# Delta rule of a hybrid layer: loop over heads written out, weight split and two products moved

## What was changed

The hardware loop over pairs of heads becomes straight code over all 64 steps (and two slots of run-in), with semaphores that count on instead of being cleared after each body; clear() clears ranges at once. The split of a head's weights is made in two parts, for the q, k, v columns and for the z columns, at places inside the slots (W0, W1). GpSimd multiplies the decay matrix by beta (EB) and the output by the gate (oz), over four units in one instruction; VectorE then makes one four-unit product for each half where it made four one-unit products of three factors (B and ga). The orders of all four engines change: among others, the convolution's three taps are spread over the slot, both halves of qs come before most of them, and the items of the inverse stand between other neighbours. What is computed stays the same.

```diff
 RING = 2
-STEPS_A_BODY = 2 * CHUNKS
+STEPS = NUM_K * CHUNKS
 
 LEAF = 32
 LOGG, NBETA, CUM, TAIL, WHOLE = range(5)
@@ -107,8 +107,13 @@
 
 def clear(nc, sems):
 
-    for s in sems:
-        nc.gpsimd.sem_clear(s)
+    nums = sorted(set(s.num for s in sems))
+    while nums:
+        n = 1
+        while n < len(nums) and nums[n] == nums[0] + n:
+            n += 1
+        nc.gpsimd.sem_clear(range(nums[0], nums[0] + n))
+        nums = nums[n:]
...
@@ -473,6 +478,16 @@
         if s.c != 2:
             M["qs_mm"].wait(eng, s.chain)
 
+    part = lambda half: slice(4 * P, WCOLS) if half else slice(0, 4 * P)
+
+    def split_hi(act, half):
+        nc.scalar.activation(wh[:, :, part(half)], wr[:, :, part(half)], ACT.Copy).then_inc(M["w_hi"].handle, 1)
+
+    def split_lo(pool, h, half):
+        M["w_hi"].wait(pool, h, half + 1)
+        nc.gpsimd.tensor_tensor(wl[:, :, part(half)], wr[:, :, part(half)], wh[:, :, part(half)].bitcast(F32), ALU.subtract
+                                ).then_inc(M["w_lo"].handle, 1)
+
     digit = lambda name, letter: name[0] == letter and name[1:].isdigit()
 
...
@@ -498,6 +513,8 @@
             m.then_inc(M["pm_mm"].handle, 1)
         elif name in ("z0", "z1"):
             h = int(name[1])
+            M["w_hi"].wait(pe, s.head, 2)
+            M["w_lo"].wait(pe, s.head, 2)
...
@@ -781,6 +798,13 @@
                 M["u_mm"].wait(act, s.k, N_AT + h + 1)
                 M["dl_mm"].wait(act, s.chain, h + 1)
                 nc.scalar.activation(u1[:, s.two, hs(h), :], b3(ybank[h]), ACT.Copy).then_inc(M["u_next"].handle, 1)
+        elif name in ("W0", "W1"):
+            half = int(name[1])
+            h = s.head if half else s.head + 1
+            if s.c == (0 if half else CHUNKS - 1) and 0 < h < NUM_K:
+                act.wait_ge(w_loaded, 16 * (h + 1))
+                M["pm_mm"].wait(act, s.k - half, USE["z1" if half else "v1"] + 1)
...
+            M["fact_ready"].wait(dve, s.head)
             y = cv[:, blk % 2, :, :]
             own = M["conv_own"]
-            for j in range(1, TAPS):
+            for j in (halves if len(halves) == 1 else range(1, TAPS)):
                 if j > 1:
                     own.wait(dve, s.k, (TAPS - 2) * blk + j - 1)
...
@@ -854,13 +878,10 @@
         elif name == "B":
             for h in halves:
                 M["kqm_ready"].wait(dve, s.k, h + 1)
-                M["et_ready"].wait(dve, s.k, h + 1)
-                M["bl_ready"].wait(dve, s.k - 1, h + 1)
-                M["fact_ready"].wait(dve, s.fact)
-                for u in range(HU * h, HU * h + HU):
-                    m = nc.vector.scalar_tensor_tensor(bn[:, u, :], kqm[:, u // 2, 0, :], fact(s.par, s.c, NBETA, u, u + 1),
-                                                       et[:, u, :], ALU.mult, ALU.mult)
-                m.then_inc(M["bn_ready"].handle, 1)
+                M["eb_ready"].wait(dve, s.k, h + 1)
+                mine = bn[:, hs(h), :].rearrange("p (b v) n -> p b v n", v=RATIO)
+                nc.vector.tensor_tensor(mine, mine, kqm[:, hb(h), 0, :].unsqueeze(2).broadcast_to([P, HB, RATIO, P]), ALU.mult
+                                        ).then_inc(M["bn_ready"].handle, 1)
         elif name == "S":
             seeds = core.merge[0].unsqueeze(1).broadcast_to([P, UNITS, LEAF])
...
@@ -945,11 +966,9 @@
             for h in halves:
                 M["ro_ready"].wait(dve, s.k, h + 1)
                 M["o_sum"].wait(dve, s.k, h + 1)
-                M["z_ready"].wait(dve, s.project, 2)
-                for u in range(HU * h, HU * h + HU):
-                    m = nc.vector.scalar_tensor_tensor(oo[:, u, :], oo[:, u, :], ro[:, u:u + 1],
-                                                       zg[:, s.ring, u // 2, u % 2 * P:(u % 2 + 1) * P], ALU.mult, ALU.mult)
-                m.then_inc(M["ga_ready"].handle, 1)
+                M["oz_ready"].wait(dve, s.k, h + 1)
+                nc.vector.tensor_tensor(oo[:, hs(h), :], qs[:, hs(h), :], wide(ro[:, hs(h)], HU), ALU.mult
+                                        ).then_inc(M["ga_ready"].handle, 1)
         elif name == "out":
             for h in halves:
...
                                         wide(fact(s.par, s.c, LOGG, HU * h, HU * h + HU), HU), ALU.mult
                                         ).then_inc(M["gm_ready"].handle, 1)
+        elif name == "EB":
+            for h in halves:
+                M["et_ready"].wait(pool, s.k, h + 1)
+                nc.gpsimd.tensor_tensor(gm[:, hs(h), :], et[:, hs(h), :],
+                                        wide(fact(s.par, s.c, NBETA, HU * h, HU * h + HU), HU), ALU.mult
+                                        ).then_inc(M["eb_ready"].handle, 1)
         elif name == "BH":
 
...
@@ -1026,6 +1051,19 @@
                 sh = st[:, hb(h), :, :].rearrange("p b v n -> p (b v) n")
                 nc.gpsimd.tensor_tensor(sh, sh, wide(fact(s.par, s.c, WHOLE, HU * h, HU * h + HU), HU), ALU.mult
                                         ).then_inc(M["s_scaled"].handle, 1)
+        elif name in ("W0", "W1"):
+            half = int(name[1])
+            h = s.head if half else s.head + 1
+            if s.c == (0 if half else CHUNKS - 1) and 0 < h < NUM_K:
+                M["pm_mm"].wait(pool, s.k - half, USE["z1" if half else "v1"] + 1)
+                split_lo(pool, h, half)
+        elif name == "oz":
+            for h in halves:
+                M["o_ready"].wait(pool, s.k, h + 1)
+                M["z_ready"].wait(pool, s.k, 2)
+                nc.gpsimd.tensor_tensor(qs[:, hs(h), :], oo[:, hs(h), :],
+                                        zg[:, s.ring, hb(h), :].rearrange("p b (v n) -> p (b v) n", v=RATIO), ALU.mult
+                                        ).then_inc(M["oz_ready"].handle, 1)
         elif name == "ro":
             for h in halves:
...
     ORDER = {engine: [item.split() for item in order.replace("\n", " ").split("|")] for engine, order in dict(
-        tensor="""c ks|p q|c qs.0|i D|i KK|p k|p v0|p v1|c qs.1|c dl.0|i E|c dl.1|i P0|c o.0|i T0|c o.1|i P1|
-            p sum|i T1|c s.0|i P2|c s.1|i T2|p z0|i P3|p kt|i T3|c gt.0|i P4|c gt.1|i T4|c out.0|i P5|i TR0|
-            c out.1|i T5|p z1|p kc|i TR1|i F|p vt0|p vt1|i N""",
-        vector="""c ks|c qs.0|p qc|i KK|i B|p kc_|c qs.1|p qg|c dl.0|i S|p kg|c dl.1|i V0|i P0|c o.0|c o.1|i V1|i P1|
-            p v0c|p sum|i V2|i P2|c s|i V3|i P3|c ga|i V4|i P4|p v0g|p v1c|i P5|p z0|p kt|p v1g|p z1|i F|c out""",
-        scalar="""p q|p q0|i D|p k|p k0|p qt|p kt_|p sqq|p v0|p v00|p sqk|i T0|c osq.0|i T1|p v1|c osq.1|i T2|
-            p v10|i T3|p v0t|c gt|i T4|p z0|p v1t|i TR0|i T5|p z1|i TR1|p kc|p vt0|p vt1|i N""",
-        gpsimd="""p q|i D0|p k|i BH.0|p v0|i BH.1|i BL.0|c ss|c d2.0|i BL.1|c d2.1|i PT.0|c ro.0|p v1|c ro.1|i PT.1|
-            p sum""").items()}
-
-    def slots(engine, stage, runs, extra, order):
-        for slot, run in enumerate(runs):
-            extra(engine, slot)
+        tensor="""c ks|p q|c qs|i D|i KK|p k|c dl.0|p v0|c dl.1|i E|c o.0|i P0|c o.1|i T0|p v1|i P1|c s.0|i T1|
+            c s.1|i P2|i T2|p sum|i P3|p z0|i T3|c gt.0|i P4|c gt.1|i T4|c out.0|i P5|i TR0|c out.1|i T5|
+            p kt|p z1|i TR1|i F|p kc|p vt0|p vt1|i N""",
+        vector="""c ks|c qs.0|p qc.1|c qs.1|p qc.2|p qc.3|i KK|i B|c dl.0|c dl.1|p qg|i S|i V0|c o.0|i P0|p kc_.1|c o.1|
+            i V1|i P1|p kc_.2|p kc_.3|c s.0|i V2|c s.1|i P2|p kg|p v0c.1|i V3|p sum|i P3|p v0c.2|p v0c.3|i V4|c ga.0|i P4|
+            c ga.1|p v0g|i P5|p z0|p v1c|p kt|p v1g|p z1|i F|c out""",
+        scalar="""p q|p q0|p W1|i D|p k|p k0|p qt|p v0|p sqq|i T0|c osq.0|i T1|p kt_|c osq.1|i T2|p sqk|p v00|p v1|p W0|i T3|
+            p v10|p v0t|p z0|c gt|i T4|i TR0|p v1t|i T5|p z1|i TR1|p kc|p vt0|p vt1|i N""",
+        gpsimd="""p q|i D0|p k|p v0|p W1|c ss|i EB|i BH.0|i BH.1|p v1|c d2|c oz.0|c ro.0|c oz.1|c ro.1|i BL|p sum|p W0|i PT""").items()}
+
+    def slots(engine, stage, extra, order):
+        for t in range(STEPS + 2):
+            extra(engine, t)
+            run = {strand: Step(t - back) for strand, back in (("p", 0), ("i", 1), ("c", 2)) if 0 <= t - back < STEPS}
             for strand, name in order:
                 if strand in run:
...
-    S = STEPS_A_BODY
-    clear(nc, [])
-    block_of([{"p": Step(0, 0, fact=0, weights=0)},
-              {"p": Step(1, 1, fact=0, weights=0), "i": Step(0, 0, fact=0, project=0)}], 0, first=True)
-    clear(nc, handles)
-
-    row_of = lambda n: n // CHUNKS - 1
-    weights_of = lambda k: (k - 2) // CHUNKS if k >= 2 else -1
-
-    def body(i, last=False):
-        total = S if last else S + 2
-        runs = []
-        for k in range(S):
-            run = {"c": Step(k, k, fact=row_of(k), project=k - 2, invert=k - 1, wo=row_of(k))}
-            if k + 1 < total:
-                run["i"] = Step(k + 1, k, fact=row_of(k + 1), project=k - 1, chain=k - 1)
-            if k + 2 < total:
```

(114 more changed lines are left out.)

89 lines of the change are left out of this document (removed).

## The program it belongs to

```python
qkvz = (x @ W_qkvz).reshape(B, S, 16, 2 * 128 + 2 * 2 * 128)   # 16 key heads, 32 value heads
q, k, v, z = ...                                              # 128, 128, 2 x 128, 2 x 128 columns a head
q, k, v = silu(causal_conv_4_taps(concat(q, k, v)))
q = l2norm(repeat(q, 2)) * 128 ** -0.5;  k = l2norm(repeat(k, 2))
g = -exp(A_log) * softplus(a + dt_bias);  beta = sigmoid(b)

def step(state, inp):                                          # over 512 tokens
    qt, kt, vt, gt, bt = inp
    state = state * exp(gt)
    delta = (vt - kt @ state) * bt
    state = state + outer(kt, delta)
    return state, qt @ state

core = core * rsqrt(mean(core * core) + EPS) * norm_weight * silu(z)
out = core.reshape(B, S, 4096) @ W_out
```

## The kernel as it stood

| | |
|---|---|
| time, median of 3 | 5112.02 us (5110.07 to 5112.17) |
| profiled execution | 5109.28 us, span 5107.6 us |
| mean granted TensorE clock | 0.885 of full speed |
| PE (TensorE matmul) busy | 4345.9 us, 85% |
| PEld (weight load, overlaps PE) busy | 3512.6 us, 69% |
| DVE (VectorE) busy | 3308.5 us, 65% |
| ACT (ScalarE) busy | 1936.2 us, 38% |
| POOL (GpSimd) busy | 1883.2 us, 37% |
| instructions | 115745 |
| instruction queues of the DMA | 6.13 MB and 1.46 MB |

### One profiled run, no edit

The page is one execution under the profiler, slowest core; times in us unless marked ns, Lnnn a source line. Parts: engine busy times, 40 slices in busy tenths (PEclk is TensorE's granted clock), DMA queues, the critical chain, the costliest instruction groups (busy, mean ns, idle before and its releaser), DMA issues. The chain is left out here.

```text
span 5107.6 us, 115745 instructions
## 1 busy us (share of the span) xinstructions
PE 4345.9 (85%) x46054; PEld 3512.6 (69%) x46054; DVE 3308.5 (65%) x6041; ACT 1936.2 (38%) x4093; POOL 1883.2 (37%) x2065
## 2 busy tenths in 40 slices
PE   4788888888888888888888888689998688699998
PEld 4677677677677677677677677577787344477777
DVE  3777777777777777777777778454555455354454
ACT  2444444444444444444444444222222233122222
POOL 1343444344354343444434434233332211133332
PEclk8888898888888888888888889699999789599999
DMA  1000000000000000000000000000000000000000
GB/s 37 4 10 8 4 10 8 4 10 8 4 10 8 4 10 8 4 10 8 4 10 2 10 2 2 30 17 26 26 15 17 1 1 1 30 27 16 27 15 17
DMA packets 20856, 59.67 MB, mean 12 GB/s; under 512 B 4176, under 2 KB 11216, under 8 KB 18128
## 3 DMA queue, kind: packets, MB, share of 16 engines
q1 hardware_dynamic: 20304, 52.09, 3.0%
HBM read 49.98 MB, written 2.10 MB: 10 GB/s over the span
## 5 line engine op out<-in xcount | busy, mean ns | idle before, releaser
L812 DVE SCALAR_TENSOR_TENSOR d_cv<-d_raw,d_tabk,d_cv 128x512 f32<-128x512 f32 x768 | 689.6, 898 | 85.8 <-ACT d_cv L720 67.7
L995 POOL TENSOR_TENSOR d_bh<-d_gm,cf 128x512 f16<-128x512 f32 x128 | 194.5, 1519 | 1117.2 <-DVE d_gm L861 1117.2
L1520 POOL TENSOR_TENSOR f_eil<-f_ea,f_eih 128x512 fp32r<-128x512 f32 x256 | 330.1, 1291 | 711.0 <-ACT f_eih L1489 711.0
L1580 DVE SCALAR_TENSOR_TENSOR f_ea<-f_eth,f_bank 128x512 f32<-128x512 f32 x256 | 176.2, 688 | 468.8 <-ACT f_eth L1503 468.8
L1503 ACT ACTIVATE f_eth<-f_bank 128x512 f32<-128x512 f32 x256 | 153.0, 598 | 794.5 <-PE f_bank L222 794.5
L222 PE MATMUL f_bank<-f_xh,f_guh 128*128 128x512 f32 x1024 | 415.4, 406 | 33.5 <-PEq L112 19.9
L222 PE MATMUL f_bank<-f_xl,f_guh 128*128 128x512 f32 x1024 | 407.0, 397 | 0.0
L222 PE MATMUL f_bank<-f_xh,f_gul 128*128 128x512 f32 x1024 | 403.9, 394 | 0.0
L222 PE MATMUL a_bank<-a_xh,a_wh 128*128 128x512 f32 x512 | 234.2, 457 | 140.6 <-issue 116.2
L1535 PE MATMUL f_bank<-f_dph,f_eih 128*128 128x256 f32 x1024 | 331.6, 324 | 13.7 <-POOL f_eil L1520 13.7
L710 ACT ACTIVATE d_raw<-a_bank 128x512 f32<-128x512 f32 x256 | 151.8, 593 | 425.0 <-PE a_bank L222 423.9
(11 more groups left out here) (305 smaller groups left out, 12321.3 us busy)
## 6 DMA issues: line engine op xcount, KB each, us to landing
f_gur<-in_gu SPq DMA_DIRECT2D x16, 1024.0 KB, 4.9
a_wr<-in_w SPq DMA_DIRECT2D x16, 768.0 KB, 4.2
f_dpr<-in_dp SPq DMA_DIRECT2D x16, 512.0 KB, 5.7
a_wor<-in_wout SPq DMA_DIRECT2D x16, 256.0 KB, 4.0
x<-in_x SPq DMA_DIRECT2D x1, 2048.0 KB, 8.4
f_sel<-in_sel SPq DMA_DIRECT2D x16, 128.0 KB, 2.1
out_x<-x SPq DMA_DIRECT2D x1, 2048.0 KB, 7.5
b_wr<-in_wqk SPq DMA_DIRECT2D x1, 1024.0 KB, 4.8
```

The costliest lines, as they stand in the source:

```text
L812: m = nc.vector.scalar_tensor_tensor(y, raw[:, blk, :, j:j + P], tap(s.par, blk, j), y, ALU.mult, ALU.add)
L995: nc.gpsimd.tensor_tensor(bh[:, hs(h), :], bn[:, hs(h), :], tile_of(core.ident, HU), ALU.add).then_inc(M["bh_ready"].handle, 1)
L1520: nc.gpsimd.tensor_tensor(il[:, g, :], a3[:, m % 2, :], ih[:, g, :].bitcast(F32), ALU.subtract).then_inc(M["il"].handle, 1)
L1580: nc.vector.scalar_tensor_tensor(a1[:, m % 2, :], th[:, m % 2, :], 1.0, bank[m % 2][:, :], ALU.add, ALU.mult).then_inc(M["a1"].handle, 1)
```

## On the chip

The edit cost 4.1% of the run time.

The kernel became slower: 5320.26 us (5316.18 to 5324.07, 4 runs) against 5111.05 us, ratio 1.0409 with a 95% interval of 1.0391 to 1.0427. The forecast was 4880 us.

What follows compares the result with a forecast made beforehand. TensorE, busy for 86% of the delta rule, was taken to set the end. The terms summed as 5112 - 130 - 35 - 150 + 80 = 4877, so 4880 us, range 4800 to 4980.

Steps and rivals of the forecast that it cites:

- the wait at the head of the projection: Projection at the head of a slot on TensorE: straight code and the moved split take back 130 of 139 us.
- 35 us for the clock: TensorE's granted clock, 0.52 and 0.71 after pauses: with some 20 pauses gone, 35 us were counted as gained.
- the product with the inverse: TensorE, L667: waits for qs behind three convolution taps on VectorE, 146 us over 64 steps; both halves now come before most.
- The instruction traffic: Instruction fetch: 7.6 MB for 115745 instructions was already that of every executed instruction, so no new fetch cost expected.
- the transposes of the gated output: TensorE, L692: waits for ga's four-factor loop, 99 us over 64 steps; ga becomes two wide products, perhaps 0.7 us each.
- the 150 us that were counted for the two waits: TensorE's waits at L667 and L692, 245 us together: 60% of them, 150 us, counted as gained.
- T2 directly behind P2 and the sums behind the squares of k: TensorE, middle of the inverse: new waits of about 1.2 us a step, 80 us in all, counted as a loss.
- The rival that I named for a slower kernel: GpSimd ahead of B, BH and transposes, engines slowing each other: inverse 4 us later, 256 us lost, about 5130; slower 0.07.

## Afterwards

### Why the prediction was wrong

The largest single cause of the loss is the place of the gate product on VectorE. The new order puts its two halves behind V4 (VectorE's transpose of the inverse's T3) and behind P4, while TensorE has the transposes that need them ahead of P4 and ahead of T4. TensorE then waits for each in turn, 3.4 us a step, and runs at half clock around these waits in the step that was looked at. With the gate product alone moved back to its place behind P3, the changed kernel took 5113.31 us instead of 5320.26 us, 207 us less, and the wait was gone. Put into a kernel with the old orders but for a later convolution of k, which took 4947.78 us, the late gate (with the convolution taps of v spread as in the change) made 5279.96 us. With all the old orders and the new products the kernel took 4905.65 us: the orders cost 415 us in all, and GpSimd's order, taken back in the changed kernel, is 52 us of it. The later convolution of k, with T2 directly behind P2 and the sums behind T2, is 42 us, measured in the kernel of 4905.65 us. Some 115 us of the 415 were not assigned to single items, and the parts were measured in different kernels, in which they need not add. That the late place works as a chain of hand-offs, and not only as lateness, is read from the timeline of one step, in which VectorE stood idle for 1.64 and 1.60 us ahead of the items before each half; no run kept the gate late and broke the chain.

- Right: straight code and the moved split remove the wait at the head of the projection. I took back 130 us; the idle time there fell from 140.6 to 10.0 us. With this part alone, old orders and old products, the kernel took 0.9821 of the time before (0.9758 to 0.9885), about 91 us less where 165 us were counted, 35 us for the clock among them. Where the rest went was not settled.
- Right: with both halves of qs ahead of most taps, the product with the inverse no longer waits (36.6 us in 16 steps before, nothing from 1000 to 2000 us after). The instruction traffic didn't grow either, as said: 7.59 MB before, 6.85 MB after.
- Wrong, the step that failed: that the transposes of the gated output would wait less since ga becomes two wide products, part of the 150 us that were counted for the two waits. (The 24.8 us stood in 15 steps, so over 64 they are 106 us and not 99.) The product did become short, 894 ns a half and 684 ns with the gate moved back, but a wait is set by where the item stands. From 1.7 us a step it grew to 3.4 us. Over 64 steps that is 217 us where some 106 had stood. With the old three-factor products in the new orders it was 5.5 us a step. The diff showed the order: on VectorE "V4, ga.0, P4, ga.1", on TensorE "gt.0, P4, gt.1". I priced the duration and took the end of the wait from it, without following the new order of the two engines against each other.
- Mis-sized: T2 directly behind P2 and the sums behind the squares of k were put at 1.2 us a step together; they waited 2.1 and 1.1 us. E, which waited for GpSimd's BH for 1.3 us a step, was not priced. But the first two are not what cost most of the time: a kernel with old orders and 5.6 us a step of them took 42 us more than the same kernel without them.
- Wrong in sign: the clock. I counted 35 us back for pauses gone; the mean granted clock of the span fell from 0.885 to 0.855, and the new pauses are in every step. In one step the clock stood at 0.50 for some 20 us, and the output projection's matmuls took 523 ns instead of 426. The Trainium skill, page "TensorE: Matmul & The Clock Gate", section "What's actually happening", says that the gate has a half and a full rate, released by activity; the windows agree, with 0.50 and 1.00 and the fall at the end of 2 us in which TensorE was busy for 0.36 us. But not every pause brought a fall: in the kernel with the gate moved back TensorE was busy for 0.10 of 2 us at 1068 us, and the clock stood at 1.00 up to 1082 us.
- The rival that I named for a slower kernel, GpSimd's products ahead of B and the gate and both engines slowing each other, fell. With the old products in the new orders the kernel took 5332.31 us, no less than 5320.26 us; in the old orders the new products gained (0.9609 against 0.9821), although the taps took 1153 ns a piece instead of 907 in the same stretch before. The Trainium skill, page "SBUF — State Buffer", section "SBUF: two separate sides", says that a GpSimd instruction that reads SBUF and a VectorE one with two SBUF inputs exclude each other on a shared port pair. The trace agrees in part: the second half of ga took 1.32 us and ended 0.55 us behind a GpSimd product that was running when it began, but the first half took 0.65 us although GpSimd was busy then too. GpSimd's added products lengthen VectorE's taps (1027 ns with them, 835 without, in the same new orders), and here that did not set the end.

### What to carry to other kernels

In a kernel whose engines take their items in fixed orders, an order is to be read in pairs: for each item that one engine waits for, see what stands ahead of it on the other engine, and whether that in turn waits for the first. Two strands that alternate in one way on the producer and in another on the consumer make a chain of hand-offs. A faster instruction in such a chain can be worth nothing: here the wide products took 5320.26 us and the old ones 5332.31 us. Where TensorE pauses in every step, add what the matmuls behind the pause lose at the lower clock; here they took 1.2 times (output projection) and 1.4 times (sums) as long.

### What the runs showed that I had not expected

- 5.6 us of waits a step in the middle of the inverse cost 42 us in 64 steps, since waits of 3.0 us a step elsewhere went and TensorE's busy time fell by 75 us. The late gate, with waits of 3.4 and 3.0 us a step, cost 207 us in one kernel and, with the taps spread, 332 us in another.
- The same products on GpSimd and VectorE were worth about 2% of the time before in the old orders and nothing measurable in the new ones.
- An order of TensorE that took 4947.78 us with one set of orders around it took 5856.49 us with another, 14.6% above before, at a mean clock of 0.809.
